# Two early fetches into buffers of their own, a sixth early tile, and index reads between copies

## The chip, the cores and the metric

The kernel runs on one core of a Trainium2 chip. The metric is the device time of one execution in microseconds (us); lower is better. The kernel before has three runs with a median of 947.3 us (945.06 to 948.67).

## The reference

The inputs are `x` (64 sequences of 64 x 1024, float32), one condition number of 16 for each sequence, 16 condition matrices of 64 x 64, a gate (1024 to 8 experts) with a bias, and for each of the 8 experts a matrix of 1024 x 1024 with a bias. What is computed:

```python
W = weights[condition]                       # one 64 x 64 matrix for each sequence
y = einsum('bct,bcd->bdt', x, W)             # 64 x 64 x 1024
logits = y @ W_gate + b_gate                 # 8 logits for each of 4096 tokens
_, top_idx = top_k(logits, 2)
y_all = relu(einsum('bsd,edh->bseh', y, W_e) + b_e)
return x + take_along_axis(y_all, top_idx[..., None], axis=2).mean(axis=2)
```

A token is one row of 1024 numbers; there are 64 x 64 = 4096. Each is sent to its two best experts, so 8192 pairs of a token and an expert are to be computed and added to `x`.

## The kernel before

**Tokens.** The 4096 tokens are 32 tiles of 128, in 8 groups of four. For each tile, SyncE loads x (L238), TensorE multiplies by the condition matrices (`product`, L460), ScalarE copies the result out of PSUM (L663) and stores it to a table of tokens in memory, `y_rows` (L669). TensorE transposes it (`transposes`, L476); ScalarE takes a rounded upper part of the transposed tile (`high`, L627) and VectorE the rest (`low`, L793). With upper and lower part a float32 product is made of three faster ones.

**Routing.** For each group TensorE computes the gate's logits (`gate`, L486 and L488, in two halves), ScalarE copies them (`logits_out`, L631), TensorE brings them to tokens as rows (`unstack`, L499), VectorE chooses the two best experts (L809 to L827), TensorE counts how many tokens each expert has so far (`ranks`, L505 to L510), and VectorE works out a slot in the expert's list for each pair (`slots`, L833 to L853). GpSimd then scatters the token numbers into `slot_table` in memory: `route`, L344, eight indirect DMAs for each group, each with one word per partition.

**Expert tiles.** The list of each expert is cut into tiles of 128 slots, 69 in all. A tile has 48 products (3 passes, 8 slices of the inner dimension, 2 halves of the outer: `products`, L524), a bias that VectorE adds (`finish`, L910), a relu on ScalarE (L687) and an indirect DMA of GpSimd that adds the rows to the output (L385 for the early tiles, L397 for the others). The output holds x by then: in part stored from the loaded tiles (L243), in part by ten copies of 1 MB from memory to memory that SyncE issues (`copy`, L267), each behind the end of the copy two before it.

**Early tiles.** The first tiles of expert 0 are computed before all groups are routed. Their slots must be full, so for some groups a floor is set (`FLOOR`): VectorE works out how many tokens are short and counts on from there. There are five; their token numbers come from `slot_table` into the buffer `first`, the first three columns by SyncE (L281) and the two others by ScalarE (L681), and GpSimd fetches the rows with them (`early`, L359). ScalarE reorders the fetched rows (`unfold`, L652), and the tile is transposed and split as the tokens' tiles are, into `a_hi` and `a_lo`. The other tiles are gathered with `idx_g` (L371) once all groups are routed.

**What sets the order.** Each engine has a program written by hand; an instruction waits on counts of semaphores and holds up all that follows on its engine. The order of transposes is given by `place`: their PSUM buffer is one, in two halves, and a half is free once `low` has read it. Early tile t is number 32 + t of the transposes. GpSimd goes through `route` and `early` one by one; SyncE goes through index reads, copies of x, biases and the next expert's chunks in order. `raw` and `bias` hold the chunks of expert 0's matrix until they are split into `w_hi` and `w_lo` (L635, L797), and later the next expert's chunks and the biases.

## Time and profile before

| what | value |
|---|---|
| median of three runs | 947.3 us |
| the profiled execution, and its span | 950.78 us, 949.1 us |
| TensorE busy | 900.0 us, 95% |
| GpSimd busy | 499.1 us, 53% |
| VectorE busy | 409.2 us, 43% |
| ScalarE busy | 293.9 us, 31% |
| products of the expert tiles (L524) in the chain that ended last | 80% of the span |
| products by the condition matrices (L460) in it | 5% |
| loads of x in it | 3% |

The span is what the trace shows of the profiled execution, from its first to its last instruction; the device time is 1.7 us more. In the chain that ended last, each piece is what the next waited for, followed back from the end. A row of the timeline gives the start and the length in microseconds, the engine, the line, the operation, the tiles written and read, the count, and in brackets how long the engine was idle before it and what ended that. "remote" is a releaser that the trace doesn't know, "issue" is idle time with no wait that the trace shows. PEclk is the mean clock that TensorE was granted: 1.00 is 2.4 GHz and 0.50 is 1.2 GHz.

### The profile page before, as it was taken

The page shows a single profiled execution, that of the slowest core. Times are in us where ns is not written, and L with a number is a line of the kernel's source. Part 1 is how long each engine was busy: PE and PEld are TensorE (multiplying, and loading weights), DVE is VectorE, ACT ScalarE, POOL GpSimd, SP SyncE. Part 2 cuts the span into 40 slices and gives each one's busy share as a digit, 9 for nine tenths or more (in the row PEclk, how much of TensorE's full clock was granted, in tenths as well). Part 3 has the DMA queues.
Part 4 walks back from the last instruction along what each step waited for, and adds up shares of the span by engine and source line. Part 5 has one row for each costly group of instructions (what it writes and reads, how often), then busy time and mean ns, then how long its engine had stood idle before and what let it go on. Part 6 is the DMA issues. An engine that isn't in the chain of part 4 may idle for free.

```text
span 949.1 us, 16408 instructions
## 1 busy us (share of the span) xinstructions
PE 900.0 (95%) x3988; PEld 705.5 (74%) x3989; DVE 409.2 (43%) x600; ACT 293.9 (31%) x383; POOL 499.1 (53%) x549
## 2 busy tenths in 40 slices
PE   8898878799999999999999999999999999999992
PEld 5454444578788888888888888888888888888882
DVE  4375556533637335533453336333733553333320
ACT  6575554021524113411332133112411331111120
POOL 4035443717676654665566555655565466555411
PEclk9999998889999999999999999999999999999997
DMA  8999859974859555845585458544955564554422
GB/s 322 405 341 339 281 184 309 313 197 94 267 128 280 108 109 125 252 101 95 117 259 126 88 96 280 108 102 99 275 107 103 129 169 100 95 104 92 87 44 44
DMA packets 51391, 163.11 MB, mean 172 GB/s; under 512 B 14178, under 2 KB 14178, under 8 KB 51202
## 3 DMA queue, kind: packets, MB, share of 16 engines
q0 software_dynamic: 26480, 77.78, 38.3%
q1 hardware_dynamic: 18546, 67.65, 20.7%
q10 hardware_dynamic: 6336, 17.34, 4.6%
q8 instruction: 12, 0.20, 0.1%
q14 instruction: 17, 0.14, 0.0%
HBM read 102.28 MB, written 70.94 MB: 183 GB/s over the span
## 4 chain that ended last, share of the span: by engine, by line
PE 91%; DMA 3%; issue 1%; ACT 1%; another core or an unknown queue 1%; DVE 1%; SPq 0%; POOL 0%; DVEq 0%; POOLq 0%; ACTq 0%
PE psO L524 80%; PE psO L460 5%; DMA rows<-in_x 3%; PE psT L476 3%; PE psG L486 2%; PE psG L488 2%; ACT w_hi L627 1%; PE psR L499 1%; DVE w_lo L793 1%; ACT ys L663 0%; POOL out L397 0%; SPq L271 0%; DVE rows L910 0%; ACT rows L687 0%
## 5 line engine op out<-in xcount | busy, mean ns | idle before, releaser
L524 PE MATMUL psO<-w_hi,a_hi 128*128 (+1 forms) x1104 | 341.9, 391 | 2.1 <-issue 2.1
L524 PE MATMUL psO<-w_lo,a_hi 128*128 (+1 forms) x1104 | 341.1, 390 | 2.7 <-issue 2.7
L524 PE MATMUL psO<-w_hi,a_lo 128*128 (+1 forms) x1104 | 340.6, 390 | 2.9 <-issue 2.9
L371 POOL DMA_INDIRECT rows<-y_rows,idx_g x256 | 264.3, 1032 | 110.6 <-issue 57.7
L524 PEld LDWEIGHTS psO<-w_hi,a_hi 128*128 128x128 f32 x1104 | 207.1, 188 | 47.3 <-issue 4.7
L524 PEld LDWEIGHTS psO<-w_hi,a_lo 128*128 128x128 f32 x1104 | 207.7, 188 | 46.4 <-issue 3.3
L524 PEld LDWEIGHTS psO<-w_lo,a_hi 128*128 128x128 f32 x1104 | 207.7, 188 | 45.6 <-issue 2.5
L935 DVE TENSOR_TENSOR a_lo<-ys,a_hi 128x1024 fp32r<-128x1024 f32 x64 | 78.5, 1226 | 117.2 <-ACT a_hi L693 77.0
L687 ACT ACTIVATE rows<-rows 128x1024 f32<-128x1024 f32 x35 | 37.1, 1060 | 281.3 <-DVE rows L910 272.9
L687 ACT ACTIVATE ys<-ys 128x1024 f32<-128x1024 f32 x34 | 36.1, 1061 | 270.7 <-DVE ys L910 243.3
L344 POOL DMA_INDIRECT slot_table<-toks,idx_all x64 | 64.3, 1005 | 94.0 <-DVEq L847 76.6
L910 DVE TENSOR_TENSOR rows<-psO,bias 128x1024 f32<-128x1024 f32 x35 | 42.8, 1224 | 141.6 <-PE psO L524 102.4
L910 DVE TENSOR_TENSOR ys<-psO,bias 128x1024 f32<-128x1024 f32 x34 | 41.6, 1224 | 135.5 <-PE psO L524 92.1
L924 DVE STREAM_TRANSPOSE ys<-rows 128x1024 f32<-128x1024 f32 x64 | 79.2, 1238 | 4.4 <-DMA rows<-y_rows,idx_g 4.4
L804 DVE TENSOR_TENSOR w_lo<-raw,w_hi 128x1024 f32 x56 | 65.3, 1222 | 34.6 <-issue 21.8
L397 POOL DMA_INDIRECT out<-rows,idx_s x32 | 60.0, 1874 | 37.9 <-POOL idx_s L393 15.6
L397 POOL DMA_INDIRECT out<-ys,idx_s x32 | 55.4, 1730 | 42.2 <-ACT ys L687 18.5
L367 POOL COPY idx_g<-idx_all 128x4 uint32 x64 | 22.6, 354 | 95.9 <-issue 60.1
L693 ACT CAST a_hi<-ys 128x1024 fp32r<-128x1024 f32 x64 | 66.9, 1045 | 10.8 <-issue 10.4
L460 PE MATMUL psO<-rows,raw 128*128 128x512 f32 x128 | 63.5, 619 | 5.2 <-DMA rows<-in_x 5.2
L793 DVE TENSOR_TENSOR w_lo<-psT,w_hi 128x512 fp32r<-128x512 f32 x64 | 41.4, 686 | 59.0 <-ACT w_hi L627 39.8
L476 PEld LDWEIGHTS psT<-ident,ys 128*128 128x128 f32 x296 | 35.9, 148 | 36.6 <-issue 34.1
(115 smaller groups left out, 443.2 us busy)
## 6 DMA issues: line engine op xcount, KB each, us to landing
raw<-in_L_ffn_W_e SPq DMA_DIRECT2D x56, 512.0 KB
rows<-in_x SPq DMA_DIRECT2D x32, 512.0 KB
y_rows<-ys ACTq DMA_DIRECT2D x32, 512.0 KB, 7.1
out<-rows SPq DMA_DIRECT2D x12, 512.0 KB
bias<-in_L_ffn_b_e SPq DMA_DIRECT2D x8, 512.0 KB
rows<-y_rows,idx_g POOLq DMA_INDIRECT x256
raw<-in_L_ffn_W_e POOLq DMA_DIRECT2D x4, 512.0 KB, 8.9
bias<-in_L_ffn_W_e POOLq DMA_DIRECT2D x4, 512.0 KB
```

Of the source, the lines that this page charges most:

```text
L344: pool.indirect_dma_start(out=table, out_offset=bass.IndirectOffsetOnAxis(ap=adr[:, g, r, s:s + 1], axis=0), in_=toks[:, n:n + 1], in_offs ...
L371: pool.indirect_dma_start(out=rows[:, slot, a * DQ:(a + 1) * DQ], out_offset=None, in_=y_parts, in_offset=bass.IndirectOffsetOnAxis(ap=idx ...
L397: pool.indirect_dma_start(out=out, out_offset=bass.IndirectOffsetOnAxis(ap=idx_s[:, m:m + 1], axis=0), in_=o_sb[m], in_offset=None, comput ...
L460: last = nc.tensor.matmul(psO[s % 2][:, h * BANK:(h + 1) * BANK], bd[:, s, :], rows[:, s, h * BANK:(h + 1) * BANK], start=True, stop=True)
L476: last = nc.tensor.transpose(psT[:, k, :], ys[:, s, k * P:(k + 1) * P], ident[:, :])
L524: last = nc.tensor.matmul(psO[p][:, h * BANK:(h + 1) * BANK], a[:, p, k * P:(k + 1) * P], w[:, bass.ds(slot + (k * H + h * BANK), BANK)], ...
L687: nc.scalar.activation(o_sb[m], o_sb[m], ACTF.Relu, scale=0.5).then_inc(s_out, 1)
L693: nc.scalar.copy(a_hi[:, m % 2, :], ys[:, m % 2, :]).then_inc(s_ahi, 1)
L804: V.tensor_tensor(w_lo[:, bass.ds(at, H)], raw[:, k, :], w_hi[:, bass.ds(at, H)], ALU.subtract).then_inc(s_split, 1)
L910: V.tensor_tensor(o_sb[m], psO[m % 2][:, :], bias[:, bass.ds((e % 2) * H, H)], ALU.add).then_inc(s_bo, 1)
L924: V.transpose(ys[:, p, :].rearrange("p (k a i) -> p k a i", k=KD, a=Q), rows[:, p, :].rearrange("p (a k j) -> p k a j", k=KD, a=Q)).then_i ...
L935: V.tensor_tensor(a_lo[:, p, :], ys[:, p, :], a_hi[:, p, :], ALU.subtract).then_inc(s_alo, 1)
```

## The change

The constant of early tiles goes from five to six, and a fourth group has a floor. Early tiles 0 and 1 are fetched into two slices of `raw` and unfolded into the two halves of `bias`; tiles 2 to 5 use `rows` and `ys` in turn, as all five did. On GpSimd, these two fetches go ahead of the scatters of the fifth group (`route(4)`, groups are numbered from 0), and each of the four others goes behind the scatters of one of the last four groups. SyncE reads all the columns of `first`, in four reads, with copies of x between them. Small tiles of VectorE that were in the first slices of `raw` move to another, and the gate's weights have a buffer of their own. On TensorE the transposes of early tiles 0 and 1 go ahead of those of the last group's tiles 30 and 31; ScalarE and VectorE follow in that order. The loops over the other tiles begin one tile later.

```diff
-    EARLY = 5
-    FLOOR = {NG - 5: EARLY - 2, NG - 4: EARLY - 1, NG - 3: EARLY}
+    EARLY = 6
+    FLOOR = {NG - 5: EARLY - 3, NG - 4: EARLY - 2, NG - 3: EARLY - 1, NG - 2: EARLY}
 
     TPE = TOK // P
     NT = 2 * TOK // P + E - 1 + EARLY
-    NL = NT + 4
+    NL = NT + 7
...
+        wg2 = sb("wg2", [P, KD, 2 * E], F32R)
...
-            return {NTILE - 1: NTILE, NTILE: NTILE - 1}.get(n, n)
+            return {NTILE: NTILE - 2, NTILE - 2: NTILE - 1, NTILE + 1: NTILE, NTILE - 1: NTILE + 1}.get(n, n)
+
+
+        fetched = [raw[:, 0, :], raw[:, 1, :]] + [rows[:, t % 2, :] for t in range(2, EARLY)]
+        unfolded = [bias[:, 0:H], bias[:, H:2 * H]] + [ys[:, t % 2, :] for t in range(2, EARLY)]
...
+                def read_first(i, c0, c1):
+
+                    for a in range(Q):
+                        sp.dma_start(first[a * R:(a + 1) * R, c0:c1], slots_by[:, c0:c1, a],
+                                     allow_slow_non_contiguous=True).then_inc(s_first[i], 16)
...
-                for a in range(Q):
-                    sp.dma_start(first[a * R:(a + 1) * R, 0:EARLY - 2], slots_by[:, 0:EARLY - 2, a],
-                                 allow_slow_non_contiguous=True).then_inc(s_first[0], 16)
-                sp.wait_ge(s_split, KD)
+                read_first(0, 0, EARLY - 3)
+                copy(0)
+                copy(1)
+                sp.wait_ge(s_sc[NG - 4], LAND)
+                read_first(1, EARLY - 3, EARLY - 2)
+                sp.wait_ge(s_t, 2 * (place(NTILE) + 1))
                 load_bias(0)
-                for c in range(len(left)):
+                copy(2)
+                copy(3)
+                sp.wait_ge(s_sc[NG - 3], LAND)
+                read_first(2, EARLY - 2, EARLY - 1)
+                copy(4)
+                copy(5)
+                sp.wait_ge(s_sc[NG - 2], LAND)
+                read_first(3, EARLY - 1, EARLY)
+                for c in range(6, len(left)):
                     copy(c)
+                sp.wait_ge(s_t, 2 * (place(NTILE + 1) + 1))
                 sp.wait_ge(s_bias, 16)
                 load_bias(1)
 
 
+                sp.wait_ge(s_un, 2)
                 sp.wait_ge(s_y, NTILE)
                 sp.wait_ge(s_rank, NG)
+                sp.wait_ge(s_sched, 1)
...
                     if t < 2:
-                        pool.wait_ge(s_y, NTILE - G + t + 1)
+                        pool.wait_ge(s_split, RAW + t + 1)
+                    elif t < 4:
+                        pool.wait_ge(s_y, NTILE - G + t - 1)
                     else:
                         pool.wait_ge(s_un, t - 1)
                     pool.indirect_dma_start(
-                        out=rows[:, t % 2, :], out_offset=None, in_=y_dram[0:P + upto * G * P, :],
-                        in_offset=bass.IndirectOffsetOnAxis(ap=first[:, t:t + 1], axis=0)).then_inc(s_yx[t % 2], 16)
+                        out=fetched[t], out_offset=None, in_=y_dram[0:P + upto * G * P, :],
+                        in_offset=bass.IndirectOffsetOnAxis(ap=first[:, t:t + 1], axis=0)).then_inc(s_yx[t if t < 2 else 2 + t % 2], 16)
...
                 route(3)
-                route(4)
                 early(0)
                 early(1)
+                route(4)
+                early(2)
                 route(5)
-                early(2)
+                early(3)
                 route(6)
-                early(3)
+                early(4)
                 route(7)
-                early(4)
+                early(5)
...
-                        if n == NTILE - 2:
-                            transposes(NTILE)
-                        if n + 1 < NTILE:
+                        if n + 1 < NTILE - 2:
...
+                        if NTILE - 2 <= n + 1 < NTILE:
+                            transposes(n + 3)
+                            transposes(n + 1)
...
                 ranks(NG - 2)
-                transposes(NTILE + 1)
                 early_products(0, {1: lambda: unstack(NG - 1), 5: lambda: ranks(NG - 1)})
...
-                    act.wait_ge(s_yx[p], 16 * (t // 2 + 1))
+                    act.wait_ge(s_yx[t if t < 2 else 2 + p], 16 * (1 if t < 2 else t // 2))
                     if t < 2:
+                        act.wait_ge(s_split, KD)
+                    elif t < 4:
                         act.wait_ge(s_yout[p], 16 * NG)
-                        act.wait_ge(s_t, 2 * (NTILE - G + t + 1))
+                        act.wait_ge(s_t, 2 * (place(NTILE - G + p) + 1))
                     else:
                         act.wait_ge(s_t, 2 * (place(NTILE + t - 2) + 1))
-                    nc.scalar.copy(ys[:, p, :].rearrange("p (k q j) -> p k q j", q=Q, k=KD),
-                                   rows[:, p, :].rearrange("p (q k j) -> p k q j", q=Q, k=KD)).then_inc(s_un, 1)
+                    nc.scalar.copy(unfolded[t].rearrange("p (k q j) -> p k q j", q=Q, k=KD),
+                                   fetched[t].rearrange("p (q k j) -> p k q j", q=Q, k=KD)).then_inc(s_un, 1)
...
+                        if n == NTILE - 1:
+                            high(NTILE)
                         if n:
                             high(n - 1)
-                        if n == NTILE - 2:
-                            unfold(0)
-
-                def read_first(c):
-                    for a in range(Q):
-                        act.dma_start(first[a * R:(a + 1) * R, c:c + 1], slots_by[:, c:c + 1, a],
-                                      allow_slow_non_contiguous=True).then_inc(s_first[c - 2], 16)
+                        if n >= NTILE - 2:
+                            unfold(n - (NTILE - 2))
...
-                high(NTILE)
+                high(NTILE + 1)
                 high(NTILE - 1)
-                unfold(1)
                 logits_out(NG - 1)
-                high(NTILE + 1)
-                act.wait_ge(s_sc[4], LAND)
-                read_first(3)
                 unfold(2)
+                high(NTILE + 2)
                 relu(tile(0, 0))
-                high(NTILE + 2)
-                act.wait_ge(s_sc[5], LAND)
-                read_first(4)
                 unfold(3)
+                high(NTILE + 3)
                 relu(tile(0, 1))
-                high(NTILE + 3)
+                unfold(4)
...
+                    if g == NG - 1:
+                        low(NTILE)
                     low(g * G + 2)
                     if g == NG - 1:
-                        low(NTILE)
+                        low(NTILE + 1)
```

GpSimd's program around the fifth group, first before and then after. `slot_table<-toks` is the scatter of slots, in eights for a group, and `first` marks an early fetch.

```order
L344 DMA slot_table<-toks,idx_all 32768x1 x24
L359 DMA rows<-y_rows,first 128x1024 x2
L344 DMA slot_table<-toks,idx_all 32768x1 x8
L359 DMA rows<-y_rows,first 128x1024
L344 DMA slot_table<-toks,idx_all 32768x1 x8
L359 DMA rows<-y_rows,first 128x1024
L344 DMA slot_table<-toks,idx_all 32768x1 x8
L359 DMA rows<-y_rows,first 128x1024
```

```order
L374 DMA slot_table<-toks,idx_all 32768x1 x16
L391 DMA raw<-y_rows,first 128x1024 x2
L374 DMA slot_table<-toks,idx_all 32768x1 x8
L391 DMA rows<-y_rows,first 128x1024
L374 DMA slot_table<-toks,idx_all 32768x1 x8
L391 DMA rows<-y_rows,first 128x1024
L374 DMA slot_table<-toks,idx_all 32768x1 x8
L391 DMA rows<-y_rows,first 128x1024
L374 DMA slot_table<-toks,idx_all 32768x1 x8
L391 DMA rows<-y_rows,first 128x1024
```

The two fetches at the head stood behind the scatters of three groups and now stand behind those of two; then each group's scatters are followed by one fetch.

TensorE's program from the last token tile's product to the first early products, before and then after. `psT<-ident` is a set of transposes, from `ys` for token tiles and for early tiles that are unfolded there, and from `bias` for the early tiles 0 and 1 after the change; `psG` is the gate and `psR` the unstacking and the ranks.

```order
L460 MATMUL psO<-rows,raw 128x512 x2
L476 MATMUL psT<-ident,ys 128x128 x8
L486 MATMUL psG<-w_hi,a_hi 16x512
...
L488 MATMUL psG<-w_lo,a_hi 8x512
L476 MATMUL psT<-ident,ys 128x128 x16
L499 MATMUL psR<-stack,idx_all 128x8 x4
L486 MATMUL psG<-w_hi,a_hi 16x512
...
L505 MATMUL psR<-mask,raw 128x32
L507 MATMUL psR<-seen,raw 128x32
L476 MATMUL psT<-ident,ys 128x128 x8
L524 MATMUL psO<-w_hi,a_hi 128x512 x2
```

```order
L488 MATMUL psO<-rows,raw 128x512 x2
L514 MATMUL psG<-w_hi,wg 16x512
...
L504 MATMUL psT<-ident,bias 128x128 x8
L504 MATMUL psT<-ident,ys 128x128 x8
L527 MATMUL psR<-stack,idx_all 128x8 x4
L504 MATMUL psT<-ident,bias 128x128 x8
L504 MATMUL psT<-ident,ys 128x128 x8
L514 MATMUL psG<-w_hi,wg 16x512
...
L538 MATMUL psR<-seen,raw 128x8
L552 MATMUL psO<-w_hi,a_hi 128x512 x2
```

Before, the sets were those of tile 30, of early tile 0 and tile 31 together, and, behind gate and ranks, of early tile 1; after, they are early tile 0, tile 30, early tile 1, tile 31, and the early products follow the ranks at once.

SyncE's program behind the last loads of x, before and then after.

```order
L281 DMA first<-slot_table 32x3x1 x4
L255 DMA bias<-in_L_ffn_b_e 128x1024
L267 DMA out<-in_x 16x16384 x10
L255 DMA bias<-in_L_ffn_b_e 128x1024
L260 DMA raw<-in_L_ffn_W_e 128x1024 x8
```

```order
L283 DMA first<-slot_table 32x3x1 x4
L278 DMA out<-in_x 16x16384 x2
L283 DMA first<-slot_table 32x1 x4
L266 DMA bias<-in_L_ffn_b_e 128x1024
L278 DMA out<-in_x 16x16384 x2
L283 DMA first<-slot_table 32x1 x4
L278 DMA out<-in_x 16x16384 x2
L283 DMA first<-slot_table 32x1 x4
L278 DMA out<-in_x 16x16384 x4
L266 DMA bias<-in_L_ffn_b_e 128x1024
L271 DMA raw<-in_L_ffn_W_e 128x1024 x8
```

Two copies now stand between the first index read and the second, two and the first bias between the second and the third, two more ahead of the fourth, and four behind it.

## Rows read from the trace of the kernel before

**Rows 1.** The page: span, and each engine’s busy time, share and instructions.

```profile
span 949.1 us, 16408 instructions
...
PE 900.0 (95%) x3988; PEld 705.5 (74%) x3989; DVE 409.2 (43%) x600; ACT 293.9 (31%) x383; POOL 499.1 (53%) x549
```

**Rows 2.** The chain that ended last: start us, us, what.

```profile
246.36 685.98 PE psO L524 x3024
```

**Rows 3.** Ten-microsecond stretches: busy us (x) of PE, PEld, DVE, ACT, POOL; PEclk, DMA, GB/s.

```profile
140.00:150.00 10.00, 5.54 (x17) 2.52 (x16) 5.03 (x16) 5.22 (x7) 2.18 (x3) 0.69 0.60 210
...
180.00:190.00 10.00, 4.04 (x10) 1.91 (x10) 2.54 (x7) 0.00 (x0) 7.41 (x8) 0.73 0.82 280
190.00:200.00 10.00, 8.57 (x31) 6.89 (x32) 2.51 (x3) 2.99 (x4) 0.53 (x1) 0.75 0.79 252
```

**Rows 4.** Timeline of TensorE, last group: start us, us, line, tiles, count, [idle before].

```profile
135.80 1.98 PE L460 MATMUL psO<-rows,raw 128*128 128x512 f32 x4
...
144.72 2.31 PE L476 MATMUL psT<-ident,ys 128*128 128x128 f32 x8 [4.35 <-DVE w_lo L793]
...
150.39 2.04 PE L460 MATMUL psO<-rows,raw 128*128 128x512 f32 x4
...
155.00 1.08 PE L476 MATMUL psT<-ident,ys 128*128 128x128 f32 x8
157.12 1.16 PE L476 MATMUL psT<-ident,ys 128*128 128x128 f32 x8 [1.04 <-DVE a_lo L793]
...
159.90 0.39 PE L486 MATMUL psG<-w_hi,a_hi 128*16 128x512 f32 x1 [0.63 <-DVE w_lo L793]
...
163.95 1.06 PE L476 MATMUL psT<-ident,ys 128*128 128x128 f32 x8
164.77 0.70 PE L524 MATMUL psO<-w_hi,a_hi 128*128 128x512 f32 x2
```

**Rows 5.** Timeline of ScalarE, two rows of the same stretch.

```profile
140.31 1.01 ACT L663 COPY ys<-psO 128x1024 f32<-128x1024 f32 x1 [4.27 <-remote]
...
155.20 0.57 ACT L631 COPY idx_all<-psG 16x512 f32<-16x512 f32 x1 [0.74 <-PE psG L488]
```

**Rows 6.** Timeline of GpSimd: scatters of slots (L344) and early fetches (L359).

```profile
130.34 0.96 POOL L344 DMA_INDIRECT slot_table<-toks,idx_all  x1 [10.69 <-DVEq L847]
...
140.50 1.02 POOL L359 DMA_INDIRECT rows<-y_rows,first  x1 [0.30 <-remote]
...
152.65 1.00 POOL L344 DMA_INDIRECT slot_table<-toks,idx_all  x1 [9.86 <-DVEq L847]
...
162.88 0.99 POOL L359 DMA_INDIRECT rows<-y_rows,first  x1 [0.30 <-issue]
167.63 0.98 POOL L344 DMA_INDIRECT slot_table<-toks,idx_all  x1 [3.76 <-DVEq L847]
...
188.58 0.97 POOL L344 DMA_INDIRECT slot_table<-toks,idx_all  x1 [0.30 <-issue]
```

**Rows 7.** Timeline of TensorE in the first two early tiles.

```profile
177.35 0.62 PE L524 MATMUL psO<-w_hi,a_lo 128*128 128x512 f32 x2
...
190.61 0.58 PE L524 MATMUL psO<-w_lo,a_hi 128*128 128x512 f32 x1 [0.83 <-issue]
```

**Rows 8.** Timeline of VectorE: a group’s slots (L833 to L853), the first addition.

```profile
150.57 0.16 DVE L833 TENSOR_SCALAR short<-psR 128x1 f32<-128x1 f32 x1
...
153.09 0.16 DVE L853 TENSOR_TENSOR seen<-seen,short_i 128x1 bf16<-128x1 bf16 x1
...
192.19 1.22 DVE L910 TENSOR_TENSOR rows<-psO,bias 128x1024 f32<-128x1024 f32 x1 [9.01 <-remote]
```

**Rows 9.** Timeline of SyncE’s queue: index reads, copies of x.

```profile
130.09 2.15 SPq L281 DMA_DIRECT2D first<-slot_table  x4
...
149.90 35.47 SPq L267 DMA_DIRECT2D out<-in_x  x10
```

**Rows 10.** The early tiles’ index buffer, the other index reads: issue to landing.

```profile
DMA to landing us min/median/max: 4.4/4.5/4.6
```

More of the change, by code:

```diff
@@ L134, in build, with small @@
         chunk = [raw[:, 0, :], raw[:, 1, :], bias[:, 0:H], bias[:, H:2 * H]]
+        taken = [G * P + 2 * P]
+        def small(n):
+            at = taken[0]
+            taken[0] += n
+            return raw[:, 2, at:at + n]
+        gb = small(E)
+        rev = small(E)
+        rev_i = small(E).bitcast(I32)
+        top = small(G)
+        w12 = small(2 * G).rearrange("p (r s) -> p r s", r=2)
+        rank_f = small(2 * G).rearrange("p (r s) -> p r s", r=2)
+        rank = small(2 * G).bitcast(I32).rearrange("p (r s) -> p r s", r=2)
+        rank_tile = small(2 * G).bitcast(I32).rearrange("p (r s) -> p r s", r=2)
+        rank_row = small(2 * G).bitcast(I32).rearrange("p (r s) -> p r s", r=2)
+        col = small(2 * G).rearrange("p (r s) -> p r s", r=2)
+        cnt_f = small(E)[0:1]
+        cnt_i = small(E)[0:1].bitcast(I32)
+        ntile_i = small(E)[0:1].bitcast(I32)
+        ntile = small(E)[0:1]
+        prefix = small(4 * E)[0:1].rearrange("p (r e) -> p r e", r=2)
+        jump = small(E)[0:1]
         words = idx_all[:, :, :].rearrange("p c a -> p (c a)").bitcast(F32)
@@ L183, in build @@
         s_sc = [sem(f"s_sc{i}") for i in range(NG)]
-        s_first = [sem(f"s_first{i}") for i in range(3)]
-        s_yx = [sem(f"s_yx{i}") for i in range(2)]
+        s_first = [sem(f"s_first{i}") for i in range(4)]
+        s_yx = [sem(f"s_yx{i}") for i in range(4)]
         s_yg = [sem(f"s_yg{i}") for i in range(2)]
@@ L750, in _ @@
                 step(0, EARLY, always)
-                with act.Fori(1, SURE // 4 - 1, 1) as i:
+                step(0, EARLY + 1, always)
+                with act.Fori(2, SURE // 4 - 1, 1) as i:
                     for c in range(4):
-                        step(i, c + 2, always)
+                        step(i, c, always)
                 there = guard(act)
-                with act.Fori(SURE // 4 - 1, (NT + 2) // 4, 1) as i:
+                with act.Fori(SURE // 4 - 1, (NT + 4) // 4, 1) as i:
                     for c in range(4):
-                        step(i, c + 2, there)
+                        step(i, c, there)
                 split_to(2 * (E - 1))
@@ L1012, in _ @@
                 ahead(EARLY)
-                with dve.Fori(1, SURE // 4 - 1, 1) as i:
+                step(0, EARLY + 1, always)
+                with dve.Fori(2, SURE // 4 - 1, 1) as i:
                     for c in range(4):
-                        step(i, c + 2, always)
+                        step(i, c, always)
                 there = guard(dve)
-                with dve.Fori(SURE // 4 - 1, (NT + 2) // 4, 1) as i:
+                with dve.Fori(SURE // 4 - 1, (NT + 4) // 4, 1) as i:
                     for c in range(4):
-                        step(i, c + 2, there)
+                        step(i, c, there)
                 split_to(2 * (E - 1))
```

82 lines of the change are left out of this document (31 added, 51 removed).

## The prediction, made before the changed kernel ran

> **What bounds the kernel now.** I began with the page: TensorE is busy 95% of a span of 949.1 us, so only its idle or slow time can be won or lost [rows 1]. The chain of waits then shows where that time is not: from 246.36 to the end stands one unbroken piece of 3024 products in 685.98 us, 0.227 us each, 48 to a tile, 63 tiles [rows 2]. Whatever happens ahead of 246 therefore moves the end by the same amount, as long as the 63 tiles still find their gathered rows in time, and nothing after it can change much, since the number of tiles stays 69 (six early ones and 63 others, or five and 64).
>
> So I asked for the stretches ahead of it. In 140 to 150 TensorE worked 5.54 of 10 us at a mean granted clock of 0.69; in 180 to 190 it started 10 matmuls, and in 190 to 200 it started 31, where 44 of 0.227 us fit; both at a granted clock near 0.74 [rows 3]. Those are the two losses: 34 and 13 matmuls short, 47 x 0.227 = 10.7 us, in the second; the first is in the timeline of TensorE. There the transposes of 144.72 stand behind 4.35 us of idle time, and what follows until 150.39 runs slowly (eight transposes 2.31 us where they take 1.08 at 155.00) [rows 4]. The clock is at its lower level, 1.2 GHz, right after the idle time, and back at 2.4 GHz by the product of 150.39.
>
> The cause is an odd one. The product of 135.80 ends at 137.78 [rows 4], but ScalarE's copy of it starts only at 140.31, after 4.27 us of idle time with "remote" as releaser [rows 5]: it heard of the end 2.5 us late. GpSimd was then in a row of scatters of one word per partition, from 130.34, and of two early fetches behind it, the last of which ends 1.3 us after the one of 140.50 has, at 142.8; TensorE's wait ends 1.9 us after that. The next rows of GpSimd are 152.65 to 163.87 and 167.63 to 189.55 [rows 6]. In the third, the longest, TensorE ends up with one product per 1.41 us (0.58 and 0.83 idle before it, "issue") [rows 7], and the first early tile's last product, which ended at 177.97, is added on VectorE only at 192.19, 2.6 us after GpSimd's row ended [rows 7, 8]. I read from this that ends on TensorE become known late from some 5.5 us into a row of scatters until about 1.8 us behind it (137.78 less 130.34 is 7.4, the first that I see late; 5.5 is an estimate from it and the 2.5 us). It is a correlation in one trace, and that is this forecast's weakest place.
>
> By the Trainium skill, "TensorE: Matmul & The Clock Gate", section "The cost: per-tile semaphore tail", an increment at a matmul's end costs about 26 ns and increments serialize; by that an end is known at once, whatever GpSimd does. The 2.5 us of row 140.31 and the 14.2 us of row 192.19 speak against it here; were it right in the changed kernel, its time would be that of rival 1.
>
> **The change part by part.** Steps are told against the profiled run (950.8 us, 949.1 of them span), which is 3.5 above the median of the three runs, 947.3; the sum is put on the median.
>
> 1. GpSimd's fifth group. The two first fetches now stand ahead of the eight scatters, and they need the first index read, which SyncE issues from 130.09 to 132.24 [rows 9]. Other reads of that buffer landed 4.5 us after issue [rows 10]: between 134.6 and 136.7. I take 134.8, then two fetches to 137.4, eight scatters in 10.16 us as from 130.34 to 140.50, to 147.5, and the third fetch, whose index came with that first read, to 148.6. So the scatters start 7.1 us later than now. TensorE's stretch from 135.80 then runs as if no scatters were there: the 4.35 us of idle time go, and the 5.67 us from 144.72 to 150.39 at the lower clock become half, 2.84. Product 31 starts at 143.2: **-7.2**. Bounds: 0, if the wait stays, and -7.2.
>
> 2. The new order of transposes. Now it takes 14.4 us from the last product (150.39) to the first early product (164.77) [rows 4]. In the new order the parts are: product and gate, 155.00 less 150.39, less the 0.82 us of one set of transposes (163.95 to 164.77): 3.8. One turn of transposes through ScalarE and VectorE and back, 157.12 less 155.00: 2.12. From the third set to the second early tile's: a turn with ScalarE's copy of logits (0.57) and an unfolding (1.01, by the copy of the same 128x1024 size) ahead of it [rows 5]: 2.12 less 0.15 for the overlap of starts and with those two, 3.55. Another turn 2.12, the last turn until the gate 159.90 less 157.12, 2.78, and gate and ranks 163.95 less 159.90, 4.05. Together 18.4: **+4.0**. Bounds: +1.9, if one turn hides behind the unstacking, and +6, if each unfolding lies open.
>
> 3. Lateness comes back, later. GpSimd's row ends at 148.6, so the end of the sixth group's ranks is known at about 150.4. VectorE then works 2.7 us on slots (150.57 to 153.25) [rows 8], and the lower half of early tile 0, for which TensorE's next turn waits, is queued behind them. That turn comes at 153.1 instead of 143.2 + 3.8 + 2.12 = 149.1: **+4.0**. Bounds: 0, and +6 if the index lands at 136.7.
>
> 4. The next row of scatters starts 2.1 us after slots begin (152.65 less 150.57), at 152.5, not earlier than now, but the transposes that are now done by 158 stand at 156.7 and 158.8. One of the two crossings to ScalarE is taken late, at the 2.5 us of row 140.31: **+2.5**. Bounds 0 and +5.0.
>
> 5. Behind such a wait the clock falls as at 144.72; there it cost 2.84, behind a wait of 4.35. Taken **+1.0**; bounds 0 and +2.8.
>
> 6. The sixth early tile costs TensorE a set of transposes, **+0.8**; its products are taken from the 64 others. One more floor adds four small VectorE steps like that of 153.09 (0.16 us each, with its gaps some 0.8 us) in the seventh group's slots, beside TensorE's products: nothing.
>
> 7. SyncE. Ten copies of x, now 149.90 to 185.37 in one run [rows 9], start some 15 us earlier, with index reads between them that ScalarE issued before. ScalarE gives up eight issues that lie beside its own work: nothing. Each index read still has a whole group's scatters, 10 us, to land in; nothing, as long as it lands in that. The stall of 180 to 192 I leave as it is: 0, with bounds -10.7 and +2.
>
> Sum: -7.2 + 4.0 + 4.0 + 2.5 + 1.0 + 0.8 = **+5.1**, 955.9 for a run like the profiled one, **952.4** by the median. What is late next is TensorE's second turn, waiting for VectorE.
>
> **The rivals.** Rival 1, no lateness returns: steps 3 to 5 are nothing, since the early fetches (wide rows, not words) do not count and the scatters reach 5.5 us only as the last turn passes. Sum -7.2 + 4.0 + 0.8 = -2.4: **944.9**. For it: the two fetches alone last 2.6 us, too little to be told apart from nothing. Against it: the first and the third row of scatters both show late ends, and the second a wait of 0.63 ahead of 159.90.
>
> Rival 2, the stall of 180 to 192 goes or shrinks. It needs GpSimd's third row, two groups of scatters with one fetch between them, 22 us without a pause; if the copies of x, now over by about 172, were part of the cause, or if the fetch between the two waits for its index and opens a gap, TensorE is not held up: -10.7, **941.7**, and with rival 1 934.2. For it: the stall is the one place with ten copies, scatters and products at once. Against it: the fetch before has no gap either, and 144.72 is late without copies. The Trainium skill, "DMA: Bandwidth & Descriptors", section "Queues, rings and completion order", has each engine's ring emptied by packets in turn and in its own order, by which an index read behind two copies on SyncE's queue lands late and so opens that gap; no row here shows a read behind a copy.
>
> Rival 3, slower still: the pause of GpSimd between its first and second row shrinks from 9.9 us [rows 6] to 3.9 (148.6 to 152.5); if TensorE has not caught up by then, it crawls at 1.41 us per matmul from 158 on as it does from 180. It decides from ten matmuls on; a second stall of that size costs 10.7: **963.1**. For it: the stall of 180 follows a pause of 3.76 us. Against: gate and ranks are only 35 matmuls, and no products are waiting yet.
>
> **How the numbers follow.** A measurement of this kernel tells about 0.5% from no change: under 942.6 is faster, over 952.0 slower. Forecast 0.38, of which slower 0.20, same 0.16, faster 0.02 (its own range 946 to 958). Rival 1 0.20: faster 0.06, same 0.13, slower 0.01. Rival 2 0.34: faster 0.25, same 0.07 (a shrunk stall), slower 0.02. Rival 3 0.08, all slower. Together faster 0.33, same 0.36, slower 0.31. The range, 937 to 960, leaves out both rivals at once and the full rival 3.
>
> **What would show it.** In the profile after: two early fetches at about 135 ahead of scatters that start at 137 (step 1); product 31 at 143 without 4 us of idle time ahead of its transposes (1); a wait of TensorE of some 4 us on VectorE near 150 (3) and one near 158 (4); the granted clock under 1 between 150 and 165 (5); first early product near 169; and a stretch of 10 us near 185 with a dozen matmuls (7). I am wrong if the early products start before 164, or if that last stretch holds over 30.

## The result, and the profile after

The changed kernel takes 956.83 us (median of 10 runs, 952.0 to 963.7), the kernel before 947.61 us in runs on the same chips (10 runs, 937.74 to 949.18). The ratio is 1.0123, with a 95% interval from 1.0082 to 1.0164: slower by 9.2 us between the medians, and by 7.8 to 15.5 us by that interval. Forecast were 952.4 us, +5.1, and a range of 937 to 960.

The profiled execution took 964.61 us, the slowest of its kernel on record. The page after, first lines, to be held against [rows 1]:

```profile
span 962.9 us, 16460 instructions
...
PE 904.8 (94%) x3997; PEld 710.4 (74%) x3998; DVE 408.9 (42%) x605; ACT 295.6 (31%) x385; POOL 495.6 (51%) x544
```

TensorE has 4.8 us more to do and some 9 us more without work. The stretches of ten microseconds show where, with the columns of [rows 3]:

```profile
140.00:150.00 10.00, 10.00 (x44) 4.82 (x44) 8.74 (x26) 4.61 (x7) 7.87 (x8) 1.00 0.87 321
150.00:160.00 10.00, 4.09 (x21) 2.56 (x19) 4.18 (x16) 3.75 (x6) 7.56 (x9) 0.73 0.61 173
160.00:170.00 10.00, 4.29 (x19) 3.89 (x20) 1.98 (x3) 2.62 (x5) 4.53 (x5) 0.50 0.81 297
170.00:180.00 10.00, 8.51 (x29) 3.75 (x28) 4.98 (x23) 1.82 (x4) 0.00 (x0) 0.58 0.58 210
...
190.00:200.00 10.00, 6.91 (x34) 5.47 (x33) 5.44 (x20) 0.00 (x0) 7.56 (x9) 0.95 0.77 256
200.00:210.00 10.00, 5.93 (x15) 4.14 (x15) 2.42 (x3) 3.07 (x4) 2.46 (x3) 0.54 0.76 238
```

Before, one of these stretches was bad (140 to 150 [rows 3]), and the early products had begun by 165 [rows 4]. Now 140 to 150 is full, and three stretches behind it are bad, at a granted clock of 0.73, 0.50 and 0.58. The second loss is still there: 34 and 15 matmuls from 190 on, where 10 and 31 stood [rows 3]. The timeline of TensorE in the last group answers to [rows 4]:

```profile
139.72 1.98 PE L488 MATMUL psO<-rows,raw 128*128 128x512 f32 x4
...
147.19 1.96 PE L488 MATMUL psO<-rows,raw 128*128 128x512 f32 x4
...
150.85 1.04 PE L504 MATMUL psT<-ident,bias 128*128 128x128 f32 x8
155.23 1.09 PE L504 MATMUL psT<-ident,ys 128*128 128x128 f32 x4 [3.34 <-DVE a_lo L819]
156.51 1.11 PE L504 MATMUL psT<-ident,ys 128*128 128x128 f32 x4 [0.19 <-DVE a_lo L819]
160.65 1.87 PE L527 MATMUL psR<-stack,idx_all 16*128 16x8 f32 x8 [3.02 <-issue]
162.45 1.97 PE L504 MATMUL psT<-ident,bias 128*128 128x128 f32 x8
169.49 1.94 PE L504 MATMUL psT<-ident,ys 128*128 128x128 f32 x8 [5.07 <-DVE a_lo L819]
172.92 0.59 PE L514 MATMUL psG<-w_hi,wg 128*16 128x512 f32 x1 [1.49 <-DVE w_lo L819]
...
179.24 0.70 PE L552 MATMUL psO<-w_hi,a_hi 128*128 128x512 f32 x2
```

The row to hold on to is the product of 139.72, which stood at 135.80 before: the whole trace is 3.9 us later there. The last product of the tokens follows after 7.47 us (14.59 before), and then 32.05 us pass until the first early product (14.38 before). From the product of tile 29 to the first early product it is 39.52 us where it was 28.97: 10.55 us, and there the change shows.

The 3.9 us are not the change's. Most of them come from instructions that it left in place, the second group's first transposes. Before and after, on TensorE:

```profile
63.37 1.16 PE L476 MATMUL psT<-ident,ys 128*128 128x128 f32 x8 [0.50 <-DVE w_lo L793]
```

```profile
66.41 1.94 PE L504 MATMUL psT<-ident,ys 128*128 128x128 f32 x8 [3.16 <-DVE w_lo L819]
```

The same wait took 0.50 us in one execution and 3.16 in the other; four of the experiments below, which have the same instructions up to there, show 0.44 to 0.55. So this wait fell in one of these executions and not in the others. That may be a part of why these kernels' runs are spread over some 10 us, and it is why a profiled run is read here from a fixed point inside it. GpSimd after, as in [rows 6], scatters (L374) and early fetches (L391):

```profile
139.34 1.02 POOL L391 DMA_INDIRECT raw<-y_rows,first  x1 [15.68 <-DMA first<-slot_table]
...
153.25 1.00 POOL L391 DMA_INDIRECT rows<-y_rows,first  x1 [0.30 <-issue]
154.55 0.98 POOL L374 DMA_INDIRECT slot_table<-toks,idx_all  x1 [0.30 <-issue]
...
164.76 0.99 POOL L391 DMA_INDIRECT rows<-y_rows,first  x1 [0.30 <-issue]
181.50 0.98 POOL L374 DMA_INDIRECT slot_table<-toks,idx_all  x1 [15.75 <-DVEq L873]
```

The fetches do go first. But the sixth group's scatters start 0.30 us behind the third fetch: the pause of 9.86 us between two rows [rows 6] is gone, and one row lasts from 139.34 to 165.75.

### The profile page after: what moved, and what is told of

It reads as the page before. It is cut to its first block, busy times and chain, and to the rows that moved or that the text cites. A ratio compares the mean times of both kernels' runs of the same rounds, so it can differ in the third digit from the quotient of the medians.

```text
span 962.9 us, 16460 instructions
## 1 busy us (share of the span) xinstructions
PE 904.8 (94%) x3997; PEld 710.4 (74%) x3998; DVE 408.9 (42%) x605; ACT 295.6 (31%) x385; POOL 495.6 (51%) x544
## 4 chain that ended last, share of the span: by engine, by line
PE 87%; DMA 4%; DVE 2%; issue 2%; ACT 1%; another core or an unknown queue 1%; SPq 0%; ACTq 0%; POOL 0%; DVEq 0%; POOLq 0%
PE psO L552 76%; PE psO L488 5%; PE psT L504 3%; DMA rows<-in_x 3%; PE psG L514 1%; PE psG L516 1%; DMA raw<-in_L_ffn_W_e 1%; DVE w_lo L819 1%; PE psR L527 1%; ACT w_hi L656 0%; ACT w_hi L670 0%; ACT ys L694 0%; DVE rows L938 0%; DVE w_lo L823 0%
## 5 line engine op out<-in xcount | busy, mean ns | idle before, releaser
L403 POOL DMA_INDIRECT rows<-y_rows,idx_g x252 | 258.1, 1024 | 109.4 <-issue 57.3
L374 POOL DMA_INDIRECT slot_table<-toks,idx_all x64 | 64.1, 1002 | 89.7 <-DVEq L873 61.9
L399 POOL COPY idx_g<-idx_all 128x4 uint32 x63 | 27.2, 432 | 103.9 <-issue 70.2
L429 POOL DMA_INDIRECT out<-rows,idx_s x31 | 55.7, 1798 | 39.1 <-POOL idx_s L425 16.5
```

The lines of the kernel that those rows point to most:

```text
L374: pool.indirect_dma_start(out=table, out_offset=bass.IndirectOffsetOnAxis(ap=adr[:, g, r, s:s + 1], axis=0), in_=toks[:, n:n + 1], in_offs ...
L403: pool.indirect_dma_start(out=rows[:, slot, a * DQ:(a + 1) * DQ], out_offset=None, in_=y_parts, in_offset=bass.IndirectOffsetOnAxis(ap=idx ...
L429: pool.indirect_dma_start(out=out, out_offset=bass.IndirectOffsetOnAxis(ap=idx_s[:, m:m + 1], axis=0), in_=o_sb[m], in_offset=None, comput ...
```

## The experiments

Most waits of TensorE in this stretch are for an instruction of ScalarE or VectorE that itself waited for TensorE ("remote", or nothing shown). So the theories differ in what puts such waits into the last group. Theory A starts from the forecast: ends on TensorE become known late in a long row of scatters. That the change costs because it makes one row of two is added from the trace after. Theory B is the longer order of turns, whatever GpSimd does. Theory C is traffic: copies of x and fetches. Theory D came from the first runs and is told behind the third. Medians and ratios to the kernel before, run beside each:

| run | median us | ratio, 95% interval | product of tile 29, first early product | between them |
|---|---|---|---|---|
| before | 947.61 | | 135.80, 164.77 | 28.97 |
| changed | 956.83 | 1.0123 (1.0082 to 1.0164) | 139.72, 179.24 | 39.52 |
| slots first | 956.61 | 1.0108 (1.0072 to 1.0143) | 134.94, 173.19 | 38.25 |
| old turns | 957.92 | 1.0141 (1.0103 to 1.0180) | 134.39, 169.94 | 35.55 |
| both | 950.51 | 1.0045 (1.0020 to 1.0070) | 133.58, 164.78 | 31.20 |
| before, one pause | 941.52 | 0.9964 (0.9938 to 0.9989) | 133.93, 162.90 | 28.97 |
| changed, one pause | 957.12 | 1.0103 (1.0056 to 1.0150) | 134.19, 170.59 | 36.40 |
| half the scatters | 927.22 | 0.9777 (0.9723 to 0.9832) | 121.38, 153.88 | 32.50 |
| both, one pause | 944.23 | 0.9976 (0.9943 to 1.0009) | 133.10, 166.64 | 33.54 |
| both, a pause in every group | 927.10 | 0.9778 (0.9739 to 0.9817) | 119.57, 151.25 | 31.68 |
| both, all rows short | 927.45 | 0.9793 (0.9755 to 0.9830) | 120.35, 151.58 | 31.23 |
| changed, all rows short | 931.53 | 0.9845 (0.9803 to 0.9887) | 120.20, 147.55 | 27.35 |
| before, all rows short | 932.85 | 0.9853 (0.9816 to 0.9890) | 121.23, 158.92 | 37.69 |
| changed, a pause in every group | 927.52 | 0.9796 (0.9762 to 0.9830) | 121.50, 151.95 | 30.45 |

**The fifth group's slots first.** On GpSimd, in the changed kernel:

```diff
-                early(0)
-                early(1)
                 route(4)
+                early(0)
+                early(1)
                 early(2)
```

> The changed kernel with one edit: GpSimd scatters the fifth group's slots ahead of the two first fetches again, all else as changed. Theory A (rows of scatters make ends on TensorE known late, and the change costs because the fifth and sixth group's rows run into one of 25 us): the pause between the two rows is back, early tile 0 comes some 5 us later, the first early product comes near 169 as forecast and not near 175; about 951 to 952, 5 under the changed kernel. Theory B (the longer order of TensorE's turns costs, whatever GpSimd does): 956 to 957, no gain, or slower, since the turn of early tile 0 now waits for a later fetch: up to 961.

Measured: 956.61 us, no gain. The two rows of scatters are apart again (129.43 to 143.15 and 154.00 to 165.22), and TensorE still waits in both:

```profile
146.78 1.94 PE L504 MATMUL psT<-ident,ys 128*128 128x128 f32 x8 [7.26 <-DVE w_lo L819]
...
168.20 0.59 PE L514 MATMUL psG<-w_hi,wg 128*16 128x512 f32 x1 [3.25 <-DVE w_lo L819]
```

The first wait, 7.26 us, is that of 144.72 in the kernel before (4.35) [rows 4] with one fetch more in the row; the second, 3.25 us ahead of the eighth group's gate, was 0.63 before. Theory A's number fails here, and the time lies in theory B's range; the next run tests that theory by itself.

**The old order of turns.** In the changed kernel, the order of transposes on TensorE and with it `high`, `unfold` and `low` on the two others:

```diff
-            return {NTILE: NTILE - 2, NTILE - 2: NTILE - 1, NTILE + 1: NTILE, NTILE - 1: NTILE + 1}.get(n, n)
+            return {NTILE - 1: NTILE, NTILE: NTILE - 1}.get(n, n)
...
                 ranks(NG - 2)
+                transposes(NTILE + 1)
```

> The changed kernel with the old order of turns on TensorE, ScalarE and VectorE (tile 30, early tile 0, tile 31, and early tile 1 behind the ranks), GpSimd as changed. Theory A: the merged row of scatters still holds up two or three crossings; 952 to 955. Theory B: the 4.0 us of the longer order and the waits that it added come back; 947 to 950.

Measured: 957.92 us; theory B fails outright and theory A's number as well. With the fetches first, TensorE waits 1.81, 0.64, 3.28, 0.95 and, ahead of the eighth group's gate, 4.91 us:

```profile
154.18 1.09 PE L504 MATMUL psT<-ident,ys 128*128 128x128 f32 x4 [3.28 <-issue]
...
164.04 0.58 PE L514 MATMUL psG<-w_hi,wg 128*16 128x512 f32 x1 [4.91 <-DVE w_lo L819]
```

**Both.** 

> The changed kernel with both edits: the fifth group's slots first and the old order of turns; left of the change are the sixth early tile, the buffers and SyncE's index reads between copies of x. Theory A: as the kernel before with one set of transposes more, 948 to 949. Theory C (the earlier copies of x, or index reads behind them, cost): still 952 or more, ratio above 1.005.

Measured: 950.51 us, between theory A's 948 to 949 and theory C's 952. Each edit alone gives nothing; with both, 3.6 us are left of 9.2 (950.51 against 946.91 of the kernel before in that session). What the first group of waits costs stays (5.17 and 0.82), what stood ahead of the eighth group's gate is down to what it was before the change:

```profile
143.33 1.09 PE L504 MATMUL psT<-ident,ys 128*128 128x128 f32 x4 [5.17 <-DVE w_lo L819]
...
158.60 0.50 PE L514 MATMUL psG<-w_hi,wg 128*16 128x512 f32 x1 [0.63 <-issue]
```

From this comes theory D: a row of scatters costs when a crossing from TensorE to ScalarE or VectorE falls in its late part, and nothing when TensorE has independent work there (so far as a row of 11 us goes; the row of 22 us stalls independent products as well [rows 3, 7]). The kernel before has the first row over a crossing and the second over gate and ranks; the changed kernel, and each half of it, has both rows over crossings. The 3.6 us that remain (1.9 to 6.6 by the interval) are in part the sixth tile's set of transposes (0.87 us each); the rest, with the longer first row as the likely place, was not taken apart, and theory C's earlier copies are not excluded for it.

**A pause in the kernel before.** Ten small instructions of GpSimd's own ahead of the eighth group's scatters:

```diff
+                def pause(n):
+                    for _ in range(n):
+                        own(nc.gpsimd.iota(idx_g[:, 0, :], pattern=[[0, Q]], base=0, channel_multiplier=1))
...
                 early(3)
+                pause(10)
                 route(7)
```

> The kernel before the change with one edit: GpSimd does ten small instructions of its own, some 3 us, between the fetch behind the seventh group's scatters and the eighth group's scatters, so that its row of 22 us is cut in two. Theory A: TensorE catches up in the pause, the stretch of one product per 1.41 us from 180 to 192 goes or shrinks to 2 us; 937 to 941. Theory C (the stall comes from copies of x or from the fetches landing, not from the length of the row): 947 to 951.

Measured: 941.52 us, 5.4 under the kernel before in that session (946.91) and half a microsecond over theory A's range. On GpSimd the row is cut by 2.6 us (in this trace the fetch ahead of the pause also waited 1.35 us for its index), and the stall of 180 to 192 [rows 3, 7] is gone altogether:

```profile
178.07 2.02 POOL L404 IOTA idx_g<- 128x4 uint32 x10
180.66 0.98 POOL L344 DMA_INDIRECT slot_table<-toks,idx_all  x1 [0.56 <-POOL idx_g L404]
```

```profile
180.00:190.00 10.00, 10.00 (x50) 8.38 (x49) 2.86 (x4) 3.08 (x4) 7.30 (x9) 1.00 0.84 269
190.00:200.00 10.00, 9.75 (x44) 7.73 (x43) 2.08 (x5) 3.18 (x4) 3.16 (x3) 1.00 0.98 327
```

The copies of x ran beside it as before, so the length of the row is what held TensorE up, and not the traffic. Between the medians only half of the 10.7 us comes home. In the trace, from the product of tile 29 to the end, it is 7.5 us (805.8 for 813.3); new waits of 0.25, 1.22 and 1.71 us, for an early tile and for gathered tiles that are now late, account for the rest. The second of them:

```profile
213.20 0.73 PE L530 MATMUL psO<-w_hi,a_hi 128*128 128x512 f32 x2 [1.22 <-DVE a_lo L799]
```

**The same pause in the changed kernel's merged row.**

```diff
                 early(2)
+                pause(10)
                 route(5)
```

> The changed kernel with a pause of GpSimd (ten small instructions of its own, 2.6 us as the run with the pause showed) between the third fetch and the sixth group's scatters, so that the merged row is two. Theory A: TensorE catches up in the pause as it did in the other run; the waits of 3.34 and 5.07 us in the last group's turns become one of some 2, the clock is back earlier; first early product 6 to 8 us earlier, 949 to 951. Theory B (the longer order of turns costs by itself): no more than 2 us, 955 to 957.

Measured: 957.12 us; theory A's number fails. It lies beside theory B's 955 to 957, but that theory had failed in the second experiment. The next scatters now start 4.5 us behind the fetch of 146.54, and the wait had already begun, in the first half of the row (the last product ended at 143.61, and ScalarE copied it at 149.58):

```profile
146.54 0.99 POOL L391 DMA_INDIRECT rows<-y_rows,first  x1 [0.30 <-issue]
...
152.07 0.98 POOL L374 DMA_INDIRECT slot_table<-toks,idx_all  x1 [2.58 <-DVEq L879]
```

```profile
153.14 1.94 PE L510 MATMUL psT<-ident,ys 128*128 128x128 f32 x8 [6.80 <-DVE a_lo L825]
...
164.92 0.59 PE L520 MATMUL psG<-w_hi,wg 128*16 128x512 f32 x1 [2.35 <-DVE w_lo L825]
```

So the merging of two rows, which I took for the cause, is not it. The first row alone is long enough, and the second one is again over a crossing.

**Half of the scatters.** In the changed kernel `for r in range(2)` in `route` becomes `for r in range(1)`, and the landing count half. The kernel leaves out the slots of the second choice, so that its output is not the reference's.

> The changed kernel with only the first choice's four scatters of each group; the slots of the second choice are left out of the table, so the later tiles gather other rows, with the same transfers. A group's row is 5.1 us. Theory A: no row is long enough, the waits of 3 us in each group go as well as those of the last group and the stall from 195: 915 to 925, granted clock near 1 throughout. Theory C (copies and fetches on the DMA queues make it late): the last group's waits stay, 945 to 955.

Measured: 927.22 us, 20 under the kernel before and 30 under the changed one. Theory C would have left the waits. The gain was 2 us less than forecast, since some waits in the last group stay (2.71 us at most), with a granted clock of 0.50 from 140 to 150.

**Six tiles and a pause.** Both edits and the pause ahead of `route(7)`. 

> The kernel with both edits (slots first, old order of turns, six early tiles) and the pause ahead of the eighth group's scatters. Theory A: the stall after 180 goes as in the kernel before with the pause, and the wait of 1.2 us that was left there near 215 for the first gathered tile goes too, since that tile is needed one tile later: 938 to 941. If six early tiles only cost: 943 to 945.

Measured: 944.23 us, 3 over theory A's range and inside the second case; not to be told apart from the kernel before. Its trace has no wait behind 185, so the sixth tile does cover the gathered tile, but it gains nothing over the kernel before with the pause (941.52).

**A pause in every group.** As the last, and in `route`:

```diff
                     for r in range(2):
+                        if r:
+                            pause(10)
                         for s in range(G):
```

> As the run with six tiles and a pause, and a pause of 2.6 us between the four scatters of the first choice and the four of the second in every group. Theory A: rows of 5.1 us only; the waits of some 3 us ahead of the first transposes of each group, and the time at the lower clock behind them, go in five groups: 5 times 4, 918 to 925. If it is the number of scatters in a group and not the row without a pause: 938 to 942.

Measured: 927.10 us (925.33 to 928.72), 2 over theory A's range, 2.2% under the kernel before, with all scatters done. It is as fast as half the scatters without pauses, so it is the row and not the number that counts. GpSimd, and TensorE's stretches:

```profile
120.29 1.95 POOL L438 IOTA idx_g<- 128x4 uint32 x10
122.52 0.97 POOL L376 DMA_INDIRECT slot_table<-toks,idx_all  x1 [0.28 <-POOL idx_g L438]
```

```profile
120.00:130.00 10.00, 10.00 (x48) 5.24 (x47) 9.09 (x29) 3.98 (x6) 7.56 (x17) 1.00 0.87 312
130.00:140.00 10.00, 3.86 (x17) 2.12 (x15) 3.49 (x14) 4.46 (x7) 7.53 (x17) 0.80 0.62 215
```

From 60 to 130 TensorE is busy throughout at a granted clock of 1.00 (one of seven stretches is shown); the kernel before had 6.86 of 10 us at 0.83 in 120 to 130. What is left is one long wait, of 5.35 us:

```profile
137.27 1.94 PE L512 MATMUL psT<-ident,bias 128*128 128x128 f32 x8 [5.35 <-issue]
```

**All rows short.** Pauses also on both sides of the first fetches and ahead of each later group's scatters: three more than in the last run, not two. 

> As the run with pauses in every group, and two pauses more, ahead of the first early fetch and behind the third, which stood in a row of 14 us there. Theory D (what costs is each crossing from TensorE to ScalarE or VectorE that falls in the late part of a row, and the lower clock behind it): the wait of 5.35 us at 137 and most of 13.7 us at the lower clock go, 916 to 921. If that wait is for the early tile's fetch and not for a late end: 925 to 928.

Measured: 927.45 us, no gain: the expectation's second case. The wait stays (6.13 us ahead of 138.86). ScalarE shows what it is for: it stood 8.51 us until the early tile's rows had landed, of a fetch issued at 130.94, and the copy of the last product and tile 30's upper parts stood behind that unfolding. First the row of ScalarE, then that of TensorE:

```profile
135.47 1.04 ACT L694 COPY bias<-raw 128x1024 f32<-128x1024 f32 x1 [8.51 <-DMA raw<-y_rows,first]
```

```profile
138.86 1.94 PE L515 MATMUL psT<-ident,bias 128*128 128x128 f32 x8 [6.13 <-DVE w_lo L830]
```

**The changed kernel with all rows short.** 

> The changed kernel, its fetches and turns as changed, with the same pauses. Theory D: the change costs through the rows alone, so that what is left of it against the run with all rows short and the old order is the longer order of turns, 4.0 us by the prediction's second step: 920 to 925. Theory B (the order of turns is the larger part): 926 or more, over 8 us behind.

Measured: 931.53 us, over theory D's range, and 4.1 behind the last run where theory B had over 8. The 4.1 us look like the forecast 4.0 for the order of turns, but they are not: here the first early product is 4.0 us *earlier* (147.55 and 151.58), and no wait in the last group is over 1.5 us. The time goes later, to gathered tiles, since GpSimd with all its pauses is now on the path (waits of 1.67, 0.44, 2.24 and 1.09 us, and a spell of 3.4 us at the lower clock).

```profile
127.79 1.96 PE L499 MATMUL psO<-rows,raw 128*128 128x512 f32 x4
...
147.55 0.70 PE L563 MATMUL psO<-w_hi,a_hi 128*128 128x512 f32 x2
...
197.15 1.09 PE L515 MATMUL psT<-ident,ys 128*128 128x128 f32 x8 [1.67 <-ACT ys L694]
...
233.91 1.09 PE L563 MATMUL psO<-w_hi,a_hi 128*128 x2 [2.24 <-DVE a_lo L974]
```

**The kernel before with all rows short.** 

> The kernel before the change, five early tiles, with the same pauses. Theory D: its rows are short as well; about 1 under the run with six tiles for the set of transposes it lacks, unless the first gathered tile, needed 11 us sooner, comes late: 918 to 922 without that, 925 to 930 with it.

Measured: 932.85 us, 15 under the kernel before, and over both ranges. Its first early tile's rows land later still: ScalarE waits 14.53 us for them, TensorE 12.17 us. With the change, whose first fetches go ahead of the slots into buffers of their own, the first early product came 11 us earlier (147.55 against 158.92).

**The changed kernel, a pause in every group.** Pauses only inside `route` and ahead of `route(7)`, as in the best run. 

> The changed kernel with a pause inside each group's scatters and one ahead of the eighth group's, three fewer than the run with all rows short, in which GpSimd with the gathered tiles came on the path (waits of 1.67, 0.44, 2.24 and 1.09 us behind 197). Theory D: rows of four scatters, a fetch and four scatters (11.5 us) still let the last group's turns through, the gathers come 7 us sooner and those waits go: 922 to 926, under the best so far. If a row of 11.5 us is too long for the longer order of turns: the waits in the last group come back, 930 to 938.

Measured: 927.52 us, between the two cases of the expectation, 29 under the changed kernel and level with the best (927.10). The waits for gathered tiles are gone, and one in the last group is back, as the other case has it:

```profile
146.05 0.58 PE L522 MATMUL psG<-w_hi,wg 128*16 128x512 f32 x1 [2.56 <-issue]
```

With pauses inside every group, then, the fetches first and the new order of turns neither gain nor lose against the old (with all rows short they lose the 4.1 us behind 197); with long rows they cost 9.2 us, 5.6 more than is left with both undone.

## Why the prediction was right or wrong

The sign and the range held, and the size, +5.1 against +9.2, was near half. The forecast had given "slower" a chance of 0.31, so that the sign is in part luck. The first early product, forecast near 169, came at 179.24, or 175.3 without the 3.9 us that are not the change's. Two steps, 4 and 5, came out far dearer than forecast, and two others, 3 and 7, hid a part of that.

1. *Step 1 held.* Forecast -7.2; the last product came 14.59 - 7.47 = 7.1 us earlier. The first fetch started 5.3 us after the first index read was issued, inside the bounds:

```profile
134.04 2.01 SPq L283 DMA_DIRECT2D first<-slot_table  x4
```

2. *Step 2 held in size.* Forecast 18.4 us from the last product to the first early product; with all rows short it is 147.55 - 127.79 = 19.8, waits of 1 us at each turn and some time at the lower clock included.

3. *Step 3 came, smaller, and by another way.* TensorE's second turn is late by some 2 to 3 us (155.23 and 156.51, in two halves), not 4.0, and not because VectorE was at slots. The end of the ranks (147.34) was late, but known at 150.01, inside GpSimd's row and not behind it as the step has it; so the slots were early enough to leave GpSimd no pause. They were over when VectorE went on waiting, for ScalarE. That took up the transposes of 150.85 only 2.85 us after their start, where it took 0.69 before (155.00 [rows 4], ScalarE at 155.69).

```profile
150.01 0.16 DVE L859 TENSOR_SCALAR short<-psR 128x1 f32<-128x1 f32 x1 [0.54 <-remote]
...
152.52 0.16 DVE L879 TENSOR_TENSOR seen<-seen,short_i 128x1 bf16<-128x1 bf16 x1
154.39 0.69 DVE L819 TENSOR_TENSOR a_lo<-psT,a_hi 128x512 fp32r<-128x512 f32 x1 [1.71 <-issue]
```

```profile
153.70 0.59 ACT L656 CAST a_hi<-psT 128x512 fp32r<-128x512 f32 x1 [1.96 <-remote]
```

4. *Step 4 was the one that failed*: "One of the two crossings to ScalarE is taken late". Two were, and not the two that the step names. Its two are those behind the transposes of early tile 1 and of tile 31. Late were that of tile 30 (156.51, over at 157.62, taken up at 159.54) and that of early tile 1 (162.45, over at 164.42, taken up at 168.03); that of tile 31 (169.49) came after GpSimd's row, which ended at 165.75, and was taken up at once.

```profile
159.54 0.59 ACT L656 CAST w_hi<-psT 128x512 fp32r<-128x512 f32 x1 [2.31 <-remote]
...
168.03 1.07 ACT L656 CAST a_hi<-psT 128x512 fp32r<-128x512 f32 x2 [6.49 <-remote]
```

TensorE's idle time of 3.02 us at 160.65 and 5.07 at 169.49 stands against 1.14 and 1.06 with all rows short (135.90 and 139.03 there), 5.9 us more, over the upper bound of 5.0.

5. *Step 5 failed with it*, since it priced the clock by one wait: 1.0 forecast, 2.8 at most. With three waits in a row the clock was at the lower level for some 24 of the 30 us from 150 to 180 (worked out from 0.73, 0.50 and 0.58 granted on the mean); in that time unstacking took 1.87 us instead of 1.05, two sets of transposes 1.97 and 1.94 instead of some 1.05, and the gate with the ranks, 172.92 to 179.24, 6.3 instead of the 4.05 of step 2. Together 4.9 us.

6. *Step 6* is 0.87 for one set in the trace; what else is in the 3.6 us that both edits leave stays open.

7. *Step 7 held*: the stall is there still, 39 matmuls short where it was 47. Index reads, three of the four behind copies of x, landed in 1.4 to 8.4 us, within a group's row. The queue rule of the Trainium skill ("DMA: Bandwidth & Descriptors", section "Queues, rings and completion order"), by which an engine takes a ring's descriptors in order, might have given rival 2 its gap. The fetch of 191.71 followed its scatters after 0.30 us, so no such gap opened.

Steps 4 and 5 make 5.9 - 2.5 + 4.9 - 1.0 = 7.3 us more than forecast, step 3 some 1 to 2 less, and the stall 1.8 less (8 matmuls of 0.227): 5.1 + 7.3 - 2 - 1.8 = 8.6, or 9.6, beside 9.2 between the medians. The 1.4 us that step 2 came out longer are left out, and one execution is set against medians, so that the closeness is not to be leaned on. Rival 1 fell, since late ends returned. Rival 2's effect did not come, but its reading was the useful one: the row of 22 us is what stalls TensorE, as the pause showed. Rival 3 named the right event, the pause between two rows that shrinks; it shrank to nothing, yet the run with a pause there shows that this was not what cost.

That ends on TensorE become known late during GpSimd's rows was only a correlation when the forecast was made. The runs with pauses and with half of the scatters make it a cause: what was changed in them was GpSimd's rows, and the waits went. The Trainium skill ("TensorE: Matmul & The Clock Gate", section "The cost: per-tile semaphore tail") puts an increment at about 26 ns; sets of transposes that ScalarE took up 1.9 and 3.6 us behind their ends (159.54 and 168.03) do not agree with that, and the measurement decides. How far into a row ends become late is not settled by the forecast's 5.5 us: in the last run, in a row of four scatters, a fetch and four scatters from 133.20, ScalarE still took up transposes at 142.72 as promptly as with all rows short (1.18 us behind the start of their set in both). By which path a scatter delays an end on TensorE, whether by its issue on GpSimd or by its transfer, no run here shows, since a pause spaces out both.

## What to carry to other kernels

Before moving transfers between the instructions of a busy queue, look at what the other engines do in the time in which that queue is busy: here a row of eight scatters cost nothing over independent work and 3 to 7 us over a hand-over between engines, and a row of 22 us stalled even independent products. Two halves of a change can each cost the whole amount, so undo them one by one and together before blaming either. And read a profiled run from a fixed point inside it, since this kernel's executions differ by some 10 us, and one wait far from the change made 2.7 us of difference between the two traces here.

## What was not expected of the hardware

Ten small instructions, 2.2 us without an indirect DMA (120.28 to 122.52), between four scatters and the next four of each group made the kernel 17 us faster (927.10 against 944.23 without them), and 20 faster than the kernel before (947.44), though GpSimd does more work with them. The runs of that kernel lie within 3.4 us, those of the kernel before in the same session within 14.9 (940.82 to 955.68), as if the waits that come and go were the rows' too; but six runs are set against 17, and the changed kernel with the same pauses spreads over 8.2 us (925.24 to 933.43), so that this is not shown. And where TensorE did not wait, its granted clock stayed at 1.00 from 60 to 130 us; the spells at 0.50 that the kernel before has there, as in 120 to 130 with 0.83 of full clock on the mean, stood behind these waits (3.27 us ahead of the transposes of 123.14).
